# Two quantile searches that begin in a bracket taken from a sample

### Which function is being tuned?

```python
def _quant_act_int8(x):
    amax = jnp.maximum(jnp.quantile(jnp.abs(x), 1.0 - 0.005), 1e-5)
    s = QMAX / amax
    return jnp.clip(jnp.round(x * s), QMIN, QMAX) / s

def _quant_w_ternary(w):
    gamma = jnp.mean(jnp.abs(w)) + 1e-5
    return jnp.clip(jnp.round(w / gamma), -1.0, 1.0) * gamma

x = x + attention_0(layernorm(x), ctx, mask)     # 16 heads of 64, 64 tokens a batch
h = layernorm(layernorm(x)) * ln_g + ln_b
h = _quant_act_int8(h) @ _quant_w_ternary(w1).T  # 128 -> 512
h = gelu(h)
x = x + _quant_act_int8(h) @ _quant_w_ternary(w2).T
x = x + attention_1(layernorm(x), ctx)           # its keys and values come from ctx alone
x = x + moe_1(layernorm(x))                      # 8 experts, 2 of them a token
```

### Which lines change?

Each search starts from a base and covers 2^20 units in the last place (an eighth of a power of two) instead of all 31 bits: 6 bits by rounds in the first, 7 in the second, then the closing stages as before. `sample` takes the 15th and 16th largest of 192 candidates in each partition (24 tokens, or 6 tokens of four runs each), a TensorE product with a constant averages them over all partitions, and `bracket` turns the mean into the base and the step sizes. The second sample is of values ahead of the Gelu, so ScalarE applies it to the mean. The bits are added in fp32 instead of or-ed as integers. A count that shows the quantile outside the bracket adds to the flag of the full search. The 16 products are laid out anew: `KV_AT[k]` of them are issued by the end of round k, `KV_NEAR[k]` ahead of closing sum k, and two ahead of the search.

```diff
-TABLE = BITS + 3 * len(LOW_BITS)
+SPAN_BITS = 20
+SAMPLE = 192
+TABLE = BITS + 2
+STEPS = [SPAN_BITS - low + 4 for low in LOW_BITS]
+KV_AT = (4, 6, 7, 8, 9, 10, 11, 12)
+KV_NEAR = (14, 15, 16, 16)
...
+def step_table():
+
+
+    p = np.arange(P, dtype=np.float32)
+    cols = []
     for low in LOW_BITS:
-        cols += [np.full(P, (1 << low) - 1), p << (low - 7), p >> (14 - low)]
-    return np.stack(cols, 1).astype(np.int32)
+        cols += [np.full(P, 2.0 ** k) for k in range(SPAN_BITS - 1, low - 1, -1)]
+        cols += [p * 2.0 ** (low - 7), p * 2.0 ** (low - 14), np.full(P, 2.0 ** (low - 7)), np.full(P, 2.0 ** (low - 14))]
...
+            act.wait_ge(sem("wabs_total"), 2)
+            nc.scalar.activation(col[:, 40:41], ps[:, 0, 0:1], ACT.Gelu, scale=col[:, 10:11]).then_inc(sem("cand1_gelu"), 1)
...
+            def sample(part):
+
+
+                n = scr[:, HID:HID + SAMPLE]
+                link(nc.vector.max(col[:, 12:20], part))
+                link(nc.vector.scalar_tensor_tensor(n, part, col[:, 19:20], part, ALU.is_lt, ALU.mult))
+                nc.vector.max(col[:, 22:30], n).then_inc(sem("dve_quantile"), 1)
+
+            def bracket(turn):
+
+
+                guess, base, ulp = col[:, 40:41], tbits[:, 0:1], col[:, 41:42]
+                exponent, round_down = bit_i[:, BITS:BITS + 1], bit_i[:, BITS + 1:BITS + 2]
+                at = sum(STEPS[:turn])
+                link(nc.vector.tensor_tensor(ulp.bitcast(i32), guess.bitcast(i32), exponent, ALU.bitwise_and))
+                link(nc.vector.scalar_tensor_tensor(base.bitcast(fp32), ulp, -(2.0 ** (SPAN_BITS - 24)), guess, ALU.mult, ALU.add))
+                link(nc.vector.tensor_tensor(base, base, round_down, ALU.bitwise_and))
+                link(nc.vector.tensor_tensor(ulp.bitcast(i32), base, exponent, ALU.bitwise_and))
+                link(nc.vector.tensor_scalar(steps_f[:, 0:STEPS[turn]], step_c[:, at:at + STEPS[turn]], ulp, 2.0 ** -23, ALU.mult, ALU.mult))
+
             def ternary_weights():
 
                 dve.wait_ge(sem("wabs_total"), 1)
+                link(nc.vector.tensor_copy(col[:, 40:41], ps[:, 0, 2:3]))
+                bracket(0)
...
+                if isinstance(t, int) and t == TILES - 4:
+                    dve.wait_ge(sem("cand0"), SAMPLE // 8)
+                    sample(cand[:, 0:SAMPLE])
...
             def search(data, rank, turn):
 
                 n = data.shape[1]
-                low = LOW_BITS[turn]
-                high = BITS - low
-                mask, upper, lower = (bit_i[:, BITS + 3 * turn + k:BITS + 3 * turn + k + 1] for k in range(3))
-                link(nc.vector.memset(tb, 0))
-                link(nc.vector.memset(step, 0))
+                high = SPAN_BITS - LOW_BITS[turn]
+                size = [steps_f[:, k:k + 1] for k in range(STEPS[turn])]
+                base, probe, more, ahead = (v.bitcast(fp32) for v in (tb, trial, step, pre))
 
                 link(nc.vector.tensor_reduce(col[:, 44:45], data.rearrange("p (s n) -> p s n", n=8)[:, :, 7], AX.X, ALU.max))
-                link(nc.vector.tensor_copy(trial, bit_i[:, 0:1]))
+                link(nc.vector.tensor_tensor(probe, base, size[0], ALU.add))
                 for k in range(high):
-                    all_sum(nc.vector.tensor_scalar(scr[:, 0:n], data, trial.bitcast(fp32), None, ALU.is_ge, ALU.add, accum_out=cnt),
-                            lambda: (link(nc.vector.tensor_tensor(tb, tb, step, ALU.bitwise_or)),
-                                     link(nc.vector.tensor_tensor(pre, tb, bit_i[:, k + 1:k + 2], ALU.bitwise_or))))
-                    link(nc.vector.tensor_scalar(step, total, float(rank), bit_f[:, k:k + 1], ALU.is_ge, ALU.mult))
+                    all_sum(nc.vector.tensor_scalar(scr[:, 0:n], data, probe, None, ALU.is_ge, ALU.add, accum_out=cnt),
+                            lambda: (link(nc.vector.tensor_tensor(base, base, more, ALU.add)) if k else None,
+                                     link(nc.vector.tensor_tensor(ahead, base, size[min(k + 1, high - 1)], ALU.add))))
+                    link(nc.vector.tensor_scalar(more, total, float(rank), size[k], ALU.is_ge, ALU.mult))
                     if k + 1 < high:
-                        link(nc.vector.tensor_tensor(trial, pre, step, ALU.bitwise_or))
-                link(nc.vector.tensor_tensor(tb, tb, step, ALU.bitwise_or))
-
-                link(nc.vector.tensor_tensor(trial, tb, mask, ALU.bitwise_or))
-                most = trial.bitcast(fp32)
-                all_sum(nc.vector.tensor_scalar(scr[:, 0:n], data, most, None, ALU.is_gt, ALU.add, accum_out=cnt))
+                        link(nc.vector.tensor_tensor(probe, ahead, more, ALU.add))
+                link(nc.vector.tensor_tensor(base, base, more, ALU.add))
+
+                link(nc.vector.tensor_tensor(probe, base, size[high - 1], ALU.add))
+                all_sum(nc.vector.tensor_scalar(scr[:, 0:n], data, probe, None, ALU.is_ge, ALU.add, accum_out=cnt))
...
+                link(nc.vector.scalar_tensor_tensor(col[:, 43:44], col[:, 47:48], 0.5, col[:, 43:44], ALU.is_lt, ALU.add))
...
-                for bits, less, scale in ((upper, -1.0, float(1 << (low - 7))), (lower, -float(1 << (14 - low)), 1.0 / (1 << (14 - low)))):
-                    link(nc.vector.tensor_tensor(trial, tb, bits, ALU.bitwise_or))
-                    link(nc.vector.tensor_scalar(absb[:, 1, :], s_ps, trial.bitcast(fp32), None, ALU.is_ge, ALU.add, accum_out=col[:, 46:47]))
+                for k in range(2):
+                    link(nc.vector.tensor_tensor(probe, base, size[high + k], ALU.add))
+                    link(nc.vector.tensor_scalar(absb[:, 1, :], s_ps, probe, None, ALU.is_ge, ALU.add, accum_out=col[:, 46:47]))
                     all_sum(nc.vector.tensor_tensor(cnt, col[:, 46:47], col[:, 47:48], ALU.is_ge))
-                    link(nc.vector.tensor_scalar(step, total, less, scale, ALU.add, ALU.mult))
-                    link(nc.vector.tensor_tensor(tb, tb, step, ALU.bitwise_or))
+                    if k == 0:
+                        link(nc.vector.scalar_tensor_tensor(col[:, 43:44], total, 0.5, col[:, 43:44], ALU.is_lt, ALU.add))
+                    link(nc.vector.tensor_scalar(more, total, -1.0, size[high + 2 + k], ALU.add, ALU.mult))
+                    link(nc.vector.tensor_tensor(base, base, more, ALU.add))
...
+                if isinstance(g, int) and g == GROUPS - 1:
+                    dve.wait_ge(sem("cand1"), g)
+                    sample(cand[:, 0:4 * SAMPLE].rearrange("p (k n) -> p k n", n=4 * HC * 8)[:, :, 3 * HC * 8:])
...
             dve.wait_ge(sem("cand1_gelu"), 1)
+            bracket(1)
+            dve.wait_ge(sem("cand1_gelu"), 2)
             quantile(cand[:, :], wide[:, :], TOK * HID, GELU_LEAST, 1)
...
-                mm(ps[:, 0, 0:2], ones[:, :], col[:, 0:2], start=True, stop=True).then_inc(sem("wabs_total"), 1)
+                mm(ps[:, 0, 0:2], ones[:, :], col[:, 0:2], start=True, stop=True)
+                pe.wait_ge(sem("dve_quantile"), 1)
+                for k in range(2):
+                    ins = mm(ps[:, 0, 2:3], mean_w[:, :], col[:, 28 + k:29 + k], start=(k == 0), stop=(k == 1))
+                ins.then_inc(sem("wabs_total"), 1)
...
+            kv_done = [0]
+
+            def products_until(n):
+
+                while kv_done[0] < n:
+                    kv1(kv_done[0])
+                    kv_done[0] += 1
+
             def quantile(turn):
 
-                for k in range(BITS - LOW_BITS[turn] + 1):
+                for k in range(SPAN_BITS - LOW_BITS[turn] + 1):
                     all_sum()
-                    if turn == 1 and k < KV:
-                        kv1(k)
+                    if turn == 1:
+                        products_until(KV_AT[k])
 
                 pe.wait_ge(sem("near_ready"), turn + 1)
                 for k in range(2):
                     ins = mm(ps[:, k, :], ones[:, :], absb[:, 0, W * k:W * k + W], start=True, stop=True)
                 ins.then_inc(sem("near_psum"), 1)
-                for _ in range(4):
+                for k in range(4):
+                    if turn == 1:
+                        products_until(KV_NEAR[k])
                     all_sum()
...
+            pe.wait_ge(sem("dve_quantile"), 3)
+            pe.wait_ge(sem("hid_ready"), GROUPS * HC)
+            for k in range(2):
+                ins = mm(ps[:, 0, 0:1], mean_w[:, :], col[:, 28 + k:29 + k], start=(k == 0), stop=(k == 1))
+            ins.then_inc(sem("wabs_total"), 1)
+            products_until(2)
...
```

More of the change, by code:

```diff
@@ L56 @@
 LOW_BITS = (14, 13)
-TABLE = BITS + 3 * len(LOW_BITS)
-def bit_table():
-    p = np.arange(P)
-    cols = [np.full(P, 1 << k) for k in range(BITS - 1, -1, -1)]
+SPAN_BITS = 20
[4 more added lines that the diff above has]
+KV_NEAR = (14, 15, 16, 16)
+def bit_table():
+    cols = [1 << k for k in range(BITS - 1, -1, -1)] + [0x7F800000, -(1 << LOW_BITS[0])]
+    return np.tile(np.array(cols, np.int32), (P, 1))
+def step_table():
```

(48 more changed lines are left out.)

### Where does the old version spend its time?

The page is one execution under the profiler, slowest core; times in us unless marked ns, Lnnn a source line. Parts: engine busy times, 40 slices in busy tenths (PEclk is TensorE's granted clock), DMA queues, the critical chain, the costliest instruction groups (busy, mean ns, idle before and its releaser), DMA issues.

```text
span 999.1 us, 19085 instructions
## 1 busy us (share of the span) xinstructions
PE 770.6 (77%) x6067; PEld 574.0 (57%) x6069; DVE 678.7 (68%) x1754; ACT 493.7 (49%) x941; POOL 445.6 (45%) x519
## 2 busy tenths in 40 slices
PE   5699999999999997235673369999996306789992
PEld 5577777777777775212251236766674205678772
DVE  2867777777777777767888677788867414334463
ACT  2465566556655654007730757888856102334440
POOL 0535554555455545100000056555856761775563
PEclk9899999999999999557876559999957557989996
DMA  9622232222322100200002010000000111232274
GB/s 239 151 59 58 58 74 71 57 57 73 69 57 57 31 4 1 85 0 0 1 0 84 1 42 3 1 2 3 15 13 17 44 51 47 76 85 81 68 201 126
DMA packets 77161, 54.00 MB, mean 54 GB/s; under 512 B 10363, under 2 KB 73086, under 8 KB 76704
## 3 DMA queue, kind: packets, MB, share of 16 engines
q1 hardware_dynamic: 72480, 44.53, 17.7%
q0 software_dynamic: 4608, 8.54, 2.6%
HBM read 23.50 MB, written 30.59 MB: 54 GB/s over the span
## 4 chain that ended last, share of the span: by engine, by line
PE 56%; DVE 15%; issue 11%; POOL 7%; ACT 7%; DMA 3%; SPq 1%; DVEq 0%; POOLq 0%; ACTq 0%
PE ps L1457 6%; PE ps L1416 6%; PE ps L1444 5%; PE ps L1402 4%; POOL rows L552 4%; PE ps L1403 3%; PE ps L1404 3%; PE ps L1434 3%; PE ps L1433 3%; PE ps L1435 3%; PE ps L1607 2%; DVE cs L993 2%; PE ps L1707 2%; PE ps L1509 2%; PE ps L1683 1%
## 5 line engine op out<-in xcount | busy, mean ns | idle before, releaser
L563 POOL DMA_INDIRECT parts<-h x80 | 79.8, 997 | 67.0 <-DVE h L1347 49.7
L458 POOL TENSOR_TENSOR sm<-sm,sinv 128x1024 f32<-128x1024 f32 x32 | 60.9, 1904 | 92.1 <-DVE sinv L955 92.1
L903 DVE COPY ctxT<-ps 64x1024 f32<-64x1024 f32 x64 | 78.5, 1227 | 33.5 <-PE ps L1435 32.9
L485 POOL TENSOR_TENSOR cs<-h,hmask 128x512 f32<-128x512 f32 x32 | 33.1, 1036 | 151.8 <-DVE col L1120 145.7
L597 ACT COPY wide<-ps 128x512 f32<-128x512 f32 x128 | 75.1, 587 | 49.1 <-PE ps L1404 44.6
L455 POOL TENSOR_TENSOR sm<-sm,smx 128x1024 f32<-128x1024 f32 x32 | 60.9, 1904 | 79.2 <-DVE smx L935 79.2
L604 ACT COPY ctxT<-ps 64x1024 f32<-64x1024 f32 x64 | 64.4, 1006 | 48.7 <-PE ps L1435 44.7
L1402 PE MATMUL ps<-x_high,split_a 128*128 (+1 forms) x256 | 82.3, 321 | 6.6 <-ACT xnT L591 4.9
L1322 DVE TENSOR_TENSOR cl_ring<-ps,ch_ring 128x256 fp32r<-128x256 f32 x40 | 17.0, 424 | 93.9 <-ACT ch_ring L794 93.9
L1444 PE MATMUL ps<-ident,sm 128*128 128x128 f32 x512 | 74.3, 293 | 4.3 <-POOL sm L458 3.1
L1403 PE MATMUL ps<-x_low,split_a 128*128 (+1 forms) x256 | 73.3, 286 | 0.0
(11 more groups left out here) (263 smaller groups left out, 2157.9 us busy)
## 6 DMA issues: line engine op xcount, KB each, us to landing
rows<-filler SPq DMA_DIRECT2D x28, 660.0 KB, 5.6
h<-rows SPq DMA_DIRECT2D x80, 66.0 KB, 1.9
cs<-parts SPq DMA_DIRECT2D x8, 512.0 KB, 4.9
ctxT<-in_ctxT SPq DMA_DIRECT2D x2, 1024.0 KB, 10.0
ctxT<-in_ctxT SPq DMA_DIRECT2D x1, 2048.0 KB, 7.5
ctxT<-in_we SPq DMA_DIRECT2D x2, 1024.0 KB, 6.5
out<-x_sb SPq DMA_DIRECT2D x8, 256.0 KB, 2.7
parts<-h POOLq DMA_INDIRECT x80, 2.3
```

Of the source, the lines that this page charges most:

```text
L563: nc.gpsimd.indirect_dma_start(ybuf[:, :], bass.IndirectOffsetOnAxis(ap=xt[:, 2 * x8 + j, D:D + 1].bitcast(i32), axis=0), y[:, 2 * q + j, ...
L903: nc.vector.tensor_copy(vp[64 * s:64 * s + 64, r, b, :], v_ps[64 * b:64 * b + 64, :]).then_inc(sem("v_dve"), 1)
```

### How fast was the old version?

| what | before |
|---|---|
| median of 3 runs | 1004.6 us (1000.59 to 1004.86) |
| profiled execution | 1000.93 us |
| its span | 999.1 us |
| granted TensorE clock, mean | 0.861 |
| busy: PE / DVE / ACT / POOL | 770.6 / 678.7 / 493.7 / 445.6 us |
| first search, first count to the first Gelu behind it | 411.30 to 459.76 us |
| second search, first count to the first use of its scale | 493.22 to 555.16 us |

### Did it help?

New time over old: 0.9652, so faster.

| | before | after |
|---|---|---|
| median | 1004.73 us (1000.59 to 1020.07, 4 runs) | 968.65 us (961.89 to 974.67, 4 runs) |
| ratio | | 0.9652, 95% interval 0.9556 to 0.9748 |
| profiled execution | 1000.93 us, span 999.1 us | 972.39 us, span 970.8 us |
| granted clock, mean | 0.861 | 0.851 |
| busy PE / DVE / ACT / POOL | 770.6 / 678.7 / 493.7 / 445.6 us | 777.7 / 649.1 / 495.0 / 446.0 us |

The account below looks back on a forecast made before the run. It took two serial VectorE-TensorE search chains, with later stages waiting for their scales, as the bound: 1004.6 - 40.5 (rounds) + 2.2 (added) + 5 (moved products) = 971.3 us; predicted 971 us, 8 times in 10 within 963 to 979.

Parts of the forecast that it names:

- The 22 rounds taken away: Both searches: each drops 11 bit rounds (17 to 6, 18 to 7), 40.5 us in all, wholly on the path.
- The price of a round: Count to count 1.47 us in the first search; product to product 2.27 or 2.17 us in the second.
- The added instructions: On the path in both searches: brackets, samples and flag terms, less resets and a copy that go; about 2.2 us.
- Six one-column instructions of the first bracket: VectorE's weight stage: bracket and a copy, each about 0.19 us to the next, 1.1 us added.
- the sample in the last group: Second search's sample, two maxima and a product over 192 columns, in VectorE's busy first product: about 1.2 us added.
- an extra flag term: Searches: 0.2 us each added, against 0.3 us of resets and a copy that go.
- The second bracket: Ahead of the second search: claimed to hide behind ScalarE's 1.15 us Gelu.
- The moved products: Second search: 1 to 4.5 us more in the first two rounds, up to 2.5 us before a closing sum; 5 us taken.
- The clock: Granted clock after the shorter searches: may shift some us either way; no term in the sum.
- The slow way out: Either search: a wrong bracket flags the full search, about 1,320 or 2,360 us; called unlikely, chance of slower 0.03.

### Why was the prediction right, and which of its terms were off?

**What bounded the stage, and the main cause.** The prediction read both searches as chains from VectorE's count over TensorE's sum back to VectorE, with every stage behind waiting for the scale. The 22 rounds taken away are the cause of the gain, and the two searches are 40.2 us shorter in the traces: with 11 unused rounds put back into the first search the kernel took 990.1 us, with 11 in the second 993.1 us, and with both 1006.7 us, against 968.7 us of the changed kernel and 1002 to 1006 us of the old one. All else of the change was in that last kernel and brought no gain.

**The price of a round.** 1.47 us in the first search and 2.17 to 2.27 us in the second, eleven of each, 40.5 us: the traces show the same periods after, the padded kernels gave them back, and the two searches shrank by 15.5 and 24.7 us. The 2.27 us were put down to a product that fills the round at the low clock. A round without any product takes 2.28 us at the low clock too: the 0.1 us is that of the TensorE sum itself, 0.37 against 0.27 us.

**The added instructions.** Six one-column instructions of the first bracket were priced at 1.1 us and measured 1.22; the sample in the last group at 1.2 us, and the first product with it grew by 1.3 us. In the first search the stage from the last count over the candidates to the scale took 20.3 us against 19.7, where the prediction had 0.2 us for an extra flag term. The Trainium skill ("VectorE: DVE Perf Modes", the section on the TRN2 errata) says that VectorE pays a fixed cost per instruction and has (N + 151) / 0.96 ns for an fp32 two-tensor add; that estimate is 158 ns for one column, and the trace has 154 to 160 ns, so it agrees. The second bracket did hide behind ScalarE's Gelu: it ended at 477.61 us and the Gelu at 477.88.

**The moved products: the mis-sized term.** The 16 key and value products had one search round each and had to share fewer. The prediction took 5 us for that, 1 to 4.5 us where two products share a round and up to 2.5 us in the closing stage. In the changed kernel's trace they cost nothing in the search: TensorE was at the full clock, one product took 1.0 us and not the 1.2 of the estimate, two took 2.0 us between two sums, and the period stayed at 2.17 us; the closing stage took 21.8 us in both traces. Where the clock was low for one product of such a round, the round took 2.68 to 2.89 us, so 0.5 to 0.7 us more and not 2; that happened with the new layout in the old kernel, and in two of the variants of the changed one. So the term measured 0 to 1 us in the search. Without it the sum would have been 966.3 us, and the measured 968.65 us lies between that and the predicted 971.3; the four runs, 961.9 to 974.7 us, can't tell them apart. That the forecast lies within 3 us of the median is in part luck: a cost that wasn't there stood in for whatever was lost behind the search.

**What was lost behind.** By ratio and trace that is some 4 us, but the ratio's interval is 10 us either way. With the new layout of the products and the old number of rounds it was 1 to 4 us. The layout alone in the old kernel made it slower, 1013.6 us and a ratio of 1.0084 (1.0035 to 1.0133), and only about 1 us of that lay in front of the second scale.

**The clock.** The prediction named it as some microseconds either way and put no term in the sum. In the two traces it is where the loss shows: the first tiles of attention 1 ran at a granted clock of 0.50 for less than 10 us in the old kernel's trace and 30 us in the new one's, and its 32 row maxima spanned 171.3 and 181.7 us. Single executions differ by as much: the changed kernel's four took spans of 960.3, 963.3, 970.8 and 973.1 us at mean clocks of 0.871, 0.866, 0.851 and 0.848. The profiled one was on the slow side, so the 11.0 us that the two traces lose behind the search overstate the loss.

**What stays open.** Why attention 1 starts at the low clock for 30 us in some executions isn't known, and neither is why the layout cost the old kernel 0.8%. The layout alone doesn't make the long start: of six traces with it four have 30 us at 0.50, but with the rounds put back into both searches attention 1 began at 0.58, 0.83 and 1.00 and its row maxima spanned 172.6 us, almost as in the old kernel. Laying TensorE products into the idle time ahead of attention 1 lifted the clock to 1.00 there; it fell to 0.50 all the same when attention 1 began, and the kernel took 971.2 us. The Trainium skill ("TensorE: Matmul & The Clock Gate", section "What's actually happening") says that activity releases the throttle. The trace agrees ahead of attention 1 and not within it, where TensorE was busy 9.9 of 10 us at 0.50 in two stretches in a row; here the measurement decides. The slow way out, a wrong bracket with the full search behind it, was priced at 1,320 us or more and happened in no run: the longest of all took 1020.07 us, and it was one of the old kernel.

### What carries over to other kernels?

When a chain of small steps across two engines holds up all others, count the steps and price one from start to start in the trace; taking steps away pays in full, and unused steps put back prove it cheaply. Work that such a chain hid has to go somewhere: check at which clock it fits, and look at the stage behind, since a cost can turn up there and not where the work was moved to. Before a few microseconds are explained from two traces, compare them with the spread of the same kernel's executions, and look for the pattern in every other trace: here four executions lay 12.8 us apart, and a link between layout and clock that six kernels seemed to bear out was absent from the traces of two. A forecast that comes out can hold a term that doesn't: measure each.

### What did the runs show that was not expected?

- The granted clock fell to 0.50 and stayed there through 30 us in which TensorE was busy 8.1, 9.9 and 9.9 of every 10 us, once straight out of 10 us at 0.97. In the last two of these stretches TensorE's matmul count was 76 to 98 against 133 to 141 at the full clock.
- A change in the order of 16 small products, some 70 us ahead of the stage that slowed down, went with a time 0.84% longer (0.35 to 1.33%), most of it behind the stage that held them.
- A round of the second search is mostly VectorE's count, 1.28 of 2.17 us, and hardly depends on the clock while TensorE has at most one product in it: 2.17 us at 1.00, 2.28 us at 0.50. With two products, one of them at the low clock, it was 2.68 to 2.89 us.
